# A fused DLRM tower: new order of the work inside a slot on TensorE and ScalarE, and a smaller share of the products for GpSimd

### Which function is being tuned?

```python
xk = x                                   # [B, 16, 256], gathered rows
for i in range(3):
    z = einsum('bfe,bge->bfge', x, xk).reshape(B, 256, E)
    z = swapaxes(z, 1, 2)
    z = relu(einsum('bcl,oc->bol', z, Ws[i]) + bs[i][None, :, None])
    z = sum(z, axis=-1)                  # [B, 16]
    outs.append(z)
    xk = broadcast_to(z[:, :, None], (B, 16, E))
h = concatenate([concatenate(outs, 1), dense_ctx], 1)
y = relu(relu(h @ W_top1 + b_top1) @ W_top2 + b_top2) @ W_top3
```

### What does the change do?

Four things change together. On TensorE the outer round, the first fold and `hidden1` of a slot stand behind `sum_pairs` instead of ahead of it, and the wait for `z_wide` stands inside the last quarter of `sum_pairs`. On ScalarE the ReLU of an outer round and of `hidden1` is issued at the beginning of the next slot, ahead of `take_turned`; `squares` move behind `relu_pairs`, and the copy of z0 (`take_side`) behind `relu_pairs` too. The reduction of layer 2 and the build of layer 3's `z_wide` move one slot on. And GpSimd takes a third block in 4 of 8 slots of a group instead of 6, so VectorE gets two more blocks in a group.

```diff
-Z_BUILD = 15
+Z_BUILD = 16
 ROUNDS = (12, 16)
 FOLD = (14, 19)
-REDUCE = (15, 20)
+REDUCE = (16, 20)
-POOL_THREE = (0, 1, 2, 4, 5, 6)
+POOL_THREE = (0, 2, 4, 6)
...
@@ gpsimd, after the loop
+            z_spread(PREV)
@@ vector, in the loop
-                    if (g := group_at(slot, REDUCE[k])) is not None and (k, g) != (0, PREV):
+                    if (g := group_at(slot, REDUCE[k])) is not None:
                         reduce_fields(k, g, outer_ps[:, FOLD_BANK[k], 0:P])
@@ scalar, in the loop
+                if slot - 1 in ROUND_AT and (ROUND_AT[slot - 1][0], ROUND_AT[slot - 1][2]) != (1, 1):
+                    relu_round(*ROUND_AT[slot - 1])
+                if (g := group_at(slot - 1, HIDDEN1)) is not None:
+                    relu_hidden1(g)
                 ahead = 3 if slot == 0 else slot + 2
                 if slot != 1:
                     take_turned(ahead)
-                if slot in ROUND_AT and (ROUND_AT[slot][0], ROUND_AT[slot][2]) != (1, 1):
-                    relu_round(*ROUND_AT[slot])
-                if (g := group_at(slot, HIDDEN1)) is not None:
-                    relu_hidden1(g)
+                if slot == STEPS - 1:
+                    relu_hidden1(LAST - 2)
+                relu_pairs(slot)
+                if slot in SIDE_AT:
+                    take_side(slot, *SIDE_AT[slot])
                 if slot != 1:
                     squares(ahead)
-                if slot in SIDE_AT and SIDE_AT[slot][0] == "z0":
-                    act.wait_ge(sums_done, slot + 1)
-                    take_side(slot, *SIDE_AT[slot])
-                relu_pairs(slot)
-                if slot in SIDE_AT and SIDE_AT[slot][0] != "z0":
-                    take_side(slot, *SIDE_AT[slot])
@@ tensor, in sum_pairs
+                                if (c, odd, s) == (1, 1, 1) and (g := group_at(k, ROUNDS[0])) is not None:
+                                    pe.wait_ge(z_wide_in, 16 * (g + 1))
@@ tensor, in outer_round
                     if q == 0 and j == 2 and k == 0:
-                        pe.wait_ge(z_wide_in, 16 * (g + 1))
                         pe.wait_ge(proj_ready, g + 1)
@@ tensor, in the loop
-                if slot in ROUND_AT:
-                    outer_round(*ROUND_AT[slot])
-                if (g := group_at(slot, FOLD[0])) is not None and g != PREV:
-                    fold(0, g)
-                if (g := group_at(slot, HIDDEN1)) is not None and slot < STEPS - 1:
-                    hidden1(g, h1_banks)
                 sum_pairs(slot)
                 if (g := group_at(slot, PROJ)) is not None:
                     project(g)
-                if (g := group_at(slot, FOLD[1])) is not None:
-                    fold(1, g)
+                for k in range(2):
+                    if (g := group_at(slot, FOLD[k])) is not None and (k, g) != (0, PREV):
+                        fold(k, g)
+                if slot in ROUND_AT:
+                    outer_round(*ROUND_AT[slot])
+                if (g := group_at(slot, HIDDEN1)) is not None and slot < STEPS - 1:
+                    hidden1(g, h1_banks)
```

### What does the profiler show before the change?

One profiled execution on the slowest core, in us unless ns is written; L12 is line 12 of the kernel. 1 busy time (PEld: TensorE's weight loads), 2 busy tenths in 40 slices (PEclk: granted clock), 3 DMA queues, 4 the chain that ended last, 5 costly groups with the idle time before them and its releaser, 6 DMA issues.

```text
span 563.2 us, 17972 instructions
## 1 busy us (share of the span) xinstructions
PE 530.0 (94%) x7520; PEld 304.1 (54%) x7520; DVE 522.1 (93%) x257; ACT 416.4 (74%) x1219; POOL 464.3 (82%) x547
## 2 busy tenths in 40 slices
PE   2777999999999999998999999999999999999997
PEld 1333454555555555554655565565555556555466
DVE  4799899999999999998999999999999999999763
ACT  3575786868868697886869788686978868697743
POOL 6899999999988989897898989889898988988100
PEclk9999999999999999999999999999999999999999
DMA  3622323232232323222232322323232232322000
GB/s 90 174 72 67 95 64 90 65 87 67 70 85 59 87 66 86 68 68 78 66 87 63 84 66 70 84 67 86 68 86 63 70 83 64 87 68 72 8 1 2
DMA packets 27969, 40.57 MB, mean 72 GB/s; under 512 B 16880, under 2 KB 17264, under 8 KB 27888
## 3 DMA queue, kind: packets, MB, share of 16 engines
q0 software_dynamic: 12288, 33.57, 21.0%
q1 hardware_dynamic: 15600, 5.86, 4.4%
HBM read 38.75 MB, written 0.66 MB: 70 GB/s over the span
## 4 chain that ended last, share of the span: by engine, by line
PE 76%; DMA 7%; DVE 7%; issue 4%; POOL 3%; SPq 1%; ACT 1%; POOLq 0%; DVEq 0%
PE sum_ps L672 37%; PE outer_ps L741 11%; PE turn_ps L652 10%; PE outer_ps L772 6%; DVE prods L232 6%; DMA z_spread<-z_cat 3%; PE sum_ps L687 3%; DMA z_wide<-z_spread 3%; PE outer_ps L751 3%; POOL emb L285 2%; PE outer_ps L787 2%; SPq L265 1%; PE sum_ps L695 1%; PE sum_ps L681 1%; POOL prods L298 1%
## 5 line engine op out<-in xcount | busy, mean ns | idle before, releaser
L232 DVE TENSOR_TENSOR prods<-turn_ps,emb_t 128x3248 f32<-128x3248 f32 (+2 forms) x126 | 442.5, 3543 | 4.5 <-ACT emb_t L488 4.5
L285 POOL DMA_INDIRECT emb<-tables,rows_sb x256 | 251.6, 983 | 44.3 <-issue 38.6
L672 PE MATMUL sum_ps<-prods,w_sb 128*32 128x272 f32 x4096 | 264.4, 399 | 1.1 <-POOL prods L232 1.1
L672 PEld LDWEIGHTS sum_ps<-prods,w_sb 128*32 128x32 f32 x4096 | 122.6, 110 | 130.9 <-issue 51.5
L515 ACT ACTIVATE relu<-sum_ps,bias_twice 128x120 f32<-128x120 f32 x256 | 90.9, 365 | 51.0 <-PE sum_ps L672 49.8
L298 POOL TENSOR_TENSOR prods<-emb_t 128x256 f32<-128x256 f32 x128 | 95.5, 746 | 18.2 <-ACT emb_t L488 16.2
L526 ACT ACTIVATE relu_k<-outer_ps,bias_k 128x2048 f32<-128x2048 f32 x44 | 87.7, 1993 | 23.5 <-PE outer_ps L741 23.5
L487 ACT COPY emb_t<-turn_ps 128x512 f32<-128x512 f32 (+1 forms) x126 | 76.2, 605 | 36.5 <-PE turn_ps L652 36.3
L232 POOL TENSOR_TENSOR prods<-emb_t 128x336 f32<-128x336 f32 (+1 forms) x128 | 95.8, 748 | 2.3
L652 PE MATMUL turn_ps<-ident_sb,emb 128*128 128x128 f32 x502 | 83.7, 290 | 7.8 <-DVE prods L232 5.8
L652 PEld LDWEIGHTS turn_ps<-ident_sb,emb 128*128 128x128 f32 x502 | 53.3, 142 | 60.9 <-issue 43.9
(11 more groups left out here) (81 smaller groups left out, 250.4 us busy)
## 6 DMA issues: line engine op xcount, KB each, us to landing
emb<-tables,rows_sb POOLq DMA_INDIRECT x256, 2.8
z_wide<-z_spread SPq DMA_DIRECT2D x15, 256.0 KB
z_spread<-z_cat SPq DMA_DIRECT2D x60, 2.0 KB, 1.8
w_sb<-w_top SPq DMA_DIRECT2D x1, 512.0 KB
z_spread<-z_wide SPq DMA_DIRECT2D x2, 256.0 KB, 3.8
w_sb<-w_top SPq DMA_DIRECT2D x1, 256.0 KB
ids_sb<-ids_t SPq DMA_DIRECT2D x1, 129.0 KB, 2.1
z_cat<-dense_b SPq DMA_DIRECT2D x1, 128.0 KB
```

The lines of the kernel that those rows point to most:

```text
L232: eng.tensor_tensor(out, every, shifted, ALU.mult).then_inc(done, 1)
L285: nc.gpsimd.indirect_dma_start(out=emb[:, k % EMB_RING, t * E:(t + 1) * E], out_offset=None, in_=tables, in_offset=bass.IndirectOffsetOnAx ...
L672: last = nc.tensor.matmul(sum_ps[s * 2 * F:(s + 1) * 2 * F, k % 2, 0:SUM_COLS], w_sb[:, c, odd, :], x[:, c, 2 * s + odd, :, :], start=c == ...
```

### What were the times without the change?

| what | value |
|---|---|
| median of 3 runs | 565.26 us |
| the profiled execution | 564.98 us, span 563.2 us |
| granted TensorE clock | 0.996 of full speed |
| PE busy | 530.0 us (94%) |
| DVE busy | 522.1 us (93%) |
| POOL busy | 464.3 us (82%) |
| ACT busy | 416.4 us (74%) |
| chain that ended last, by engine | PE 76%, DMA 7%, DVE 7%, issue 4%, POOL 3% |

### What did the forecast say?

The prediction took VectorE and TensorE, both nearly full, as the bound: 565.3 + 4.0 (longer products) - 5 (fold waits) + 5 (new stall) = 569 us, range 559 to 580 us.

### Did it help?

Change in run time: +0.85%.

The changed kernel takes 570.54 us (median of 6 runs, 569.74 to 571.99) beside 565.16 us for the kernel before (median of 6 runs): ratio 1.0085, 95% interval 1.0059 to 1.0109. The profiled execution has a span of 567.6 us, beside 563.2 us before.

What follows compares the result with a forecast made beforehand.

Steps and rivals of the forecast that it cites:

- +4 us (longer products on VectorE): VectorE: two more slots of 3360 instead of 3248 elements per group, 134 ns each, 4.0 us more in 15 groups.
- -5 us (waits saved): VectorE: about 5 us of its 6.6 us wait for the folds goes, as the reduction stands one slot later.
- +5 us (a new stall): ReLU ahead of the copies on ScalarE, after a later round: 0.3 to 0.4 us stall per group, some 5 us.
- VectorE and TensorE are both nearly full: In the slots: VectorE's added work adds to the end, its saved waits come off, unless another engine is driven later.
- time that VectorE mostly does not wait for: TensorE's added slack for the z_wide transfer, which the prediction gave no term in its sum.
- The way to the other side: TensorE runs ahead, ScalarE's backlog stays inside that lead, 11.1 us of waits vanish for 4.0 us work: 558 us; faster by over 0.5%: 0.27.

### Why the time came out at 570.5 us, and what the prediction had right and wrong

The main cause is one move in the new order on ScalarE: the squares (every row times itself, for the slot after next) stand behind the ReLU of the pairs instead of ahead of it. With that move alone undone, the changed kernel took 562.4 us instead of 570.5, and the two sets of runs do not overlap (562.0 to 566.2 us, 569.7 to 572.0). TensorE needs the squares two slots later only, but ScalarE works its queue in order, so they stand between TensorE's sums and what follows on ScalarE, the ReLU of the outer round above all: 0.63, 0.70, 0.20 and 0.11 us of them lie on the chain of one group, 1.6 us together. The ReLU holds the fold and the next copies of turned rows, these hold VectorE, and VectorE holds the next transposes: a loop of 33.23 us per group of 8 slots. Before, an undisturbed group took 32.39 us, in which TensorE was never idle. The difference is 0.84 us in each of the 13 groups that can be compared, 10.9 us. Against it stands a gain: TensorE waits 1.1 us for the z_wide transfer where it waited 15.9 us (the waits of PE, 7.1 us, and of PEld added), and the irregular long periods, 5.2 us in all, are gone but for 0.4 us. The sum is 10.9 - 5.2 + 0.4 = 6.1 us, and with 1.7 us given back at the start and the end it is the 4.4 us by which the span grew.

Not all of that gain is the work of the new place of the wait, inside the pair sums. With the squares ahead of the pairs again and the wait in that same place, TensorE waited 8.0 us for the transfer (in a somewhat long execution, 565.1 us), so a part of the gain seems to come from the longer period itself, which gives the transfer more time; this is argued, not shown. All of the change but the squares made the kernel about 3 us faster (562.4 beside 565.6 us). The new split of the blocks alone did as much in the kernel before (562.3 beside 565.9 us); what the new order on TensorE is worth by itself, and what the move of the squares does in the kernel before, was not tried.

The page "PSUM — Partial Sum Buffer" of the Trainium skill, section "Engine vs sequencer instructions", says that ScalarE's queue is strictly first in, first out. By that rule an instruction that nobody needs soon still holds all behind it; the trace agrees: the first round of layer 2 ends at 329.44 us, and its ReLU starts at 330.06 us, behind squares that started at 329.54 us.

The prediction said 569 us, slower, for a range of 559 to 580 us. The direction and the size were right, but by luck: of its three terms, +4 us (longer products on VectorE), -5 us (waits saved) and +5 us (a new stall), the first is 0 and the third is 10.9 us, and these errors cancelled.

- **VectorE and TensorE are both nearly full, so what VectorE does more adds to the end: wrong.** Both were over 92% busy, but only TensorE set the period. The term for the two longer products in a group (+4.0 us) is 0 in the changed kernel: with the old split of the blocks between GpSimd and VectorE put back it took 570.6 us. In the kernel before, the new split alone made it 3.6 us faster (562.3 us), because TensorE then waited less for z_wide; with that transfer's writes left out, the same edit was worth 0.5 us. A longer product does take more time, 3637 beside 3533 ns, 104 ns where 134 were taken, but it was not on the path.
- **The gain of 5 us from VectorE's waits for the folds: the right size from the wrong place.** That wait did fall, from 6.6 to 2.8 us, but VectorE's idle time was not what counted: what was gained, 5.2 - 0.4 = 4.8 us, is that of the long periods. Behind them stood TensorE's wait for z_wide, which the prediction named and set aside, as time that VectorE mostly does not wait for. Without the trip of z0 through DRAM the kernel before took 559.0 us, beside 565.9 us with it: that wait and what followed from it had cost 6.9 us.
- **The new stall of VectorE for the copied rows (+5 us): the right place, mis-sized, and its cause named only in part.** The waits came behind the rounds, as 0.60 and 0.26 us in each group, and the period grew by 0.84 us; the prediction gave 0.3 to 0.4 us. It blamed the ReLU ahead of the copies, and a round that ends later. With the copies put ahead of the ReLU again the kernel took 586.6 us, 16 us more, since then TensorE waited for the ReLU. With the squares ahead of the pairs the wait of 0.26 us went and the one of 0.60 us fell to 0.37 us: so the squares made up more than half of the stall, and 0.67 of the 0.84 us of the longer period (33.23 - 32.56 us); what the other 0.17 us are is not shown. The prediction did not speak of the squares at all, though the diff moves them. It also took 333.44 us for the start of the second copy in the kernel before; that is the first copy's, the second starts at 333.90 us. It ends at 334.37 us, as said, and the product that needs it starts at 334.66 us.
- **The way to the other side (558 us, ScalarE's backlog inside TensorE's lead)** is near what the change does with the squares in their old place, 562.4 us. What is left there are long periods in some groups, in which TensorE waits for z_wide, and these 0.17 us. The 4.0 us of new work that this way counts cost nothing here either, as far as the changed kernel and the kernel before show.

### What carries over to other kernels?

When two engines are both over 90% busy, follow the chain through one steady period before putting a price on either: the one whose own work fills the period sets it, and work added to the other is free as long as the chain does not touch it (here two longer products in a group cost nothing in one kernel, and the other became 3.6 us faster with them). In an engine that runs its queue in order, put what nobody needs soon where the engine would wait anyway, never between a late input and the instruction that others wait for; an engine busy for 25.4 of 33.2 us can set the period if its order is bad. And look at periods one by one: a mean of 32.8 us was 32.4 us with a loss in four of 13 groups, and a long period and a lossy one have different cures.

The page "Perfetto Trace Analysis" of the Trainium skill, section "Identifying the Most-Contended Engine", advises to find the bottleneck engine by occupancy (TensorE by its weight loads and MFU, not by its matmuls) and to optimize that engine first. In the changed kernel this gives VectorE, with 92% beside 53% of weight loads. The measurement decides otherwise: with less work on VectorE the kernel took the same 570.6 us. The engine to mend was ScalarE, the least busy of the four, and its order, not its load. The next section of that page, "Optimization Strategy", says to find the gaps on the chosen engine and the semaphore behind each, and that was of use: VectorE's two gaps per group led here to the copies, and the chain from there to the squares.

### What did the runs show that was not expected?

The trip of z0 through DRAM does not take the same time in each group. From the first of its four writes to the issue of the read it took about 2.9 us in most groups of the kernel before and 4.4 to 4.9 us in five of them:

```profile
219.07 1.73 SPq L265 DMA_DIRECT2D z_spread<-z_cat  x4
221.98 0.34 SPq L269 DMA_DIRECT2D z_wide<-z_spread  x1
251.46 1.73 SPq L265 DMA_DIRECT2D z_spread<-z_cat  x4
256.39 0.34 SPq L269 DMA_DIRECT2D z_wide<-z_spread  x1
```

The issue itself was as short in both of these (1.73 us), so the late part is the landing of 2 KB writes. The DMA records show what goes with it. The core's instruction queue (q8) moves a packet of about 16 KB every 9 us or so. In the kernel before, one fell into the first 2.8 us of each of the five late trips and of none of the nine others seen between 60 and 530 us. The same split holds for the kernel before with the new split of the blocks (five of 4.3 to 4.5 us, nine of 2.8 to 3.2 us) and for the changed kernel (six of 3.9 to 4.7 us with a packet, eight of 2.8 to 3.8 us without). That the packet makes the writes late is likely by this, but no run moved it. In the changed kernel the trip is no faster (the read waited 27.1 us for the writes in 15 groups, 24.3 us before); it is only waited for later. Why the trips without such a packet take 3.6 to 3.8 us in most groups of the changed kernel, beside 2.9 us before, and why a smaller share of the products for GpSimd makes the waits shorter, stays open.

Also unexpected is how small a step separates the two regimes: 1.6 us of squares on the chain of a group turns a kernel in which TensorE sets the period into one in which no engine is full.
